# Attention over parameter tokens, then a gated feed-forward layer: the order of the attention chunks and the place of the halo among them

**Profiler page.** The page is one execution under the profiler, slowest core; times in us unless marked ns, Lnnn a source line. Parts: engine busy times, 40 slices in busy tenths (PEclk is TensorE's granted clock), DMA queues, the critical chain, the costliest instruction groups (busy, mean ns, idle before and its releaser), DMA issues.

```text
span 1264.7 us, 18811 instructions; the slowest of 8 cores (1260.0 to 1264.7 us)
## 1 busy us (share of the span) xinstructions
PE 1226.7 (97%) x5990; PEld 582.0 (46%) x5990; DVE 793.5 (63%) x1360; ACT 418.1 (33%) x579; POOL 318.2 (25%) x350
## 2 busy tenths in 40 slices
PE   3998999999999999999999999999999999999996
PEld 1443554554645544444444444444444444444442
DVE  4770397785876867843863674387357666665633
ACT  1330331422423324322322332231144344433442
POOL 3000403314123032032103102211324433443333
PEclk9999999999999999999999999999999999999998
DMA  8998513312224051243123203225963444434231
GB/s 179 194 172 147 168 33 82 119 34 86 82 59 134 9 118 50 84 101 125 42 51 110 99 10 100 92 77 82 202 176 130 136 128 120 139 129 120 87 129 67
DMA packets 95153, 132.86 MB, mean 105 GB/s; under 512 B 67520, under 2 KB 67520, under 8 KB 92240
## 3 DMA queue, kind: packets, MB, share of 16 engines
q1 hardware_dynamic: 91600, 107.54, 29.1%
q0 software_dynamic: 3168, 23.07, 10.9%
q10 hardware_dynamic: 288, 1.05, 0.3%
HBM read 96.48 MB, written 42.21 MB: 110 GB/s over the span
## 4 chain that ended last, share of the span: by engine, by line
PE 97%; DVE 1%; DMA 1%; issue 0%; another core or an unknown queue 0%; POOL 0%; ACT 0%; DVEq 0%; POOLq 0%; ACTq 0%
PE ps_s L506 35%; PE ps_o L553 34%; PE ps_v L630 9%; PE ps_k L600 9%; PE ps_r L615 9%; PE ps_e L553 1%; DMA xr<-xin 1%; DVE st L770 0%; DVE st L771 0%; PE ps_o L485 0%; POOL x1b L474 0%; ACT zb L726 0%; DVE zb L957 0%; ACT gT L693 0%
## 5 line engine op out<-in xcount | busy, mean ns | idle before, releaser
L506 PE MATMUL ps_s<-ln1T,K_sb 128*128 128x512 bf16 (+2 forms) x2304 | 446.4, 357 | 2.5 <-ACT gT L693 1.4
L553 PE MATMUL ps_o<-V_sb,gT 128*128 128x512 bf16 x1984 | 433.1, 379 | 4.5 <-DMA V_sb<-vv 3.4
L506 PEld LDWEIGHTS ps_s<-ln1T,K_sb 128*128 128x128 bf16 x2304 | 225.8, 98 | 222.0 <-issue 5.6
L553 PEld LDWEIGHTS ps_o<-V_sb,gT 128*128 128x128 bf16 x1984 | 193.3, 98 | 236.7 <-issue 5.7
L693 ACT ACTIVATE gT<-ps_s 128x512 bf16<-128x512 f32 (+2 forms) x288 | 158.3, 550 | 280.0 <-PE ps_s L506 279.8
L861 DVE TENSOR_TENSOR tmp<-gT 128x512 f32<-128x512 bf16 (+2 forms) x279 | 188.4, 676 | 71.5 <-ACT gT L693 56.0
L869 DVE TENSOR_TENSOR acc<-acc,tmp 128x512 f32<-128x512 f32 (+2 forms) x279 | 177.0, 634 | 0.9
L393 POOL TENSOR_TENSOR st<-st,half 128x1 f32<-128x1 f32 x62 | 44.3, 715 | 429.4 <-DVE st L823 339.2
L630 PE MATMUL ps_v<-Wv_sb,kaT 128*128 128x512 bf16 x512 | 115.7, 379 | 0.0
L615 PE MATMUL ps_r<-Wr_sb,xrT 128*128 128x512 bf16 x512 | 115.7, 379 | 0.0
L600 PE MATMUL ps_k<-xkT,Wk_sb 128*128 128x512 bf16 x512 | 111.8, 379 | 0.0
(11 more groups left out here) (94 smaller groups left out, 691.2 us busy)
## 6 DMA issues: line engine op xcount, KB each, us to landing
x1s<-yb SPq DMA_DIRECT2D x32, 512.0 KB, 3.0
x1b<-x1s SPq DMA_DIRECT2D x32, 512.0 KB, 3.2
out<-x1b SPq DMA_DIRECT2D x32, 512.0 KB, 2.7
xr<-xin SPq DMA_DIRECT2D x31, 512.0 KB, 4.9
xa<-xin SPq DMA_DIRECT2D x27, 512.0 KB, 5.8
ln2d<-ln2b SPq DMA_DIRECT2D x33, 256.0 KB, 2.2
K_sb<-kT POOLq DMA_DIRECT2D x8, 1024.0 KB, 35.3
V_sb<-vv POOLq DMA_DIRECT2D x8, 1024.0 KB, 82.6
```

Of the source, the lines that this page charges most:

```text
L506: i = pe.matmul(ps_s[use % 3][:, 0:COLS[c]], K_sb[:, o + d * 512:o + d * 512 + 128], ln1T[:, d * 512:d * 512 + COLS[c]], start=(d == 0), s ...
L553: i = pe.matmul(bank[:, h * 512:(h + 1) * 512], gT[:, s * 512 + o:s * 512 + o + 128], V_sb[:, s * D + h * 512:s * D + (h + 1) * 512], star ...
```

**Starting point.**

- time, median of 3 runs: 1268.85 us (1267.53 to 1271.22)
- the profiled execution: time, span: 1265.8 us, 1264.7 us
- spans of the 8 cores: 1260.0 to 1264.7 us
- TensorE busy: 1226.7 us (97%)
- VectorE, ScalarE, GpSimd busy: 793.5, 418.1, 318.2 us

**Task.**

```python
x = x + LN(attn(LN(x)))            # x: (4, 8192, 1024)
x = x + LN(ffn(LN(x)))

def attn(inputs):                  # K, V: (4096, 1024) parameter tokens
    g = gelu(inputs @ K.T)
    return (g / norm(g, axis=-1) * sqrt(4096)) @ V

def ffn(x):
    x_prev = x shifted by one token, zeros in front
    xr = mu_r * x + (1 - mu_r) * x_prev
    xk = mu_k * x + (1 - mu_k) * x_prev
    r = sigmoid(xr @ W_r.T)
    return r * (square(relu(xk @ W_k.T)) @ W_v.T)
```

**Modification.** The second chunk becomes one of four tiles, and the run of four chunks of three tiles begins one place later; the halo's columns go to chunk 2 and its sums to chunks 2 to 5. Chunk 0 still prepares four first layer norms for chunk 1: those of four tiles instead of three tiles and the halo. All else follows from these constants.

```diff
-TILES = [4, 3, 3, 3, 3, 4, 4, 4, 4]
-HALO = 1
-HV = 4
+TILES = [4, 4, 3, 3, 3, 3, 4, 4, 4]
+HALO = 2
+HV = 5
```

**Estimate beforehand.** TensorE was taken to bound the kernel where the change acts. The GELU wait's -1.4 us and the longer transpose's +0.7 us summed to about -0.7 us, so 1268.2 us, range 1264.8 to 1271.8 us.

**After the run.** New time over old: 0.9979, so close to no change.

| | before | after |
|---|---|---|
| time, median of 9 runs | 1268.55 us | 1266.2 us |
| ratio, undisturbed runs | | 0.9979 (0.9969 to 0.9989) |
| the profiled execution: time, span | 1265.8, 1264.7 us | 1266.2, 1265.1 us |
| in it, from chunk 1's first score to the feed-forward layer, cores 0 to 3 | 778.27 to 778.29 us | 776.71 us |
| the same, cores 4 to 7 | 778.25 to 778.30 us | 777.61 to 779.99 us |

A forecast was written before the change was run, and what follows sets the result against it.

The forecast's parts named there:

- Only two waits: TensorE between 82.6 and 700 us: only waits of 3.4 us for the last values and 1.4 us for a GELU can answer.
- TensorE's wait of 1.4 us for a GELU: Start of chunk 2: the GELU comes late behind chunk 1's second layer norm; the wait was expected to go, -1.4 us.
- The reason given for it: Chunk 1: VectorE reads the first attention tile late, behind five halo sums and row sums, and takes chunk 0's left-over tiles.
- the two left-over tiles of chunk 0: Load on chunk 1 besides the halo; moving the halo one chunk on was to separate the two loads.
- The fourth value tile of chunk 1: Chunk 1 after the change: claimed to give it slack; no size of its own.
- The longer transpose of chunk 1's fourth layer-norm tile: Before chunk 1: 128 rows instead of 16 delay the last values, perhaps 1.5 us with the lower clock; half counted, +0.7 us.

**Why the prediction was right.**

The forecast was 1268.2 us, a change of 0.7 us that would not count, with 0.84 for a time within 0.3%. The kernel before took 1268.55 us and the changed one 1266.2 us, inside the range and within 0.3%. The gain was larger than forecast, and its interval (ratio 0.9969 to 0.9989) is clear of zero. The range was 7 us wide, three times the gain, so that the time lay in it says less than the trace does.

- **Only two waits can answer, since the matmuls stay the same: held.** From chunk 1's first score to the feed-forward layer core 0 took 778.27 us before and 776.71 us after, and cores 1 to 3 the same to 0.02 us. These 1.56 us are, to 0.02 us, all in one place: the scores of the chunk behind the one with the halo's columns (the halo is the extra token, whose sums of values VectorE takes), 43.18 us before and 41.60 us after.
- **TensorE's wait of 1.4 us for a GELU goes: held, and it is the main cause.** It cost 1.56 us: 1.40 us of standing still, and the rest in slower matmuls behind it (37.86 us for 232 of them, where 256 take 41.60 us without the wait). It came from two loads of VectorE in one chunk. VectorE stood idle for 7.86 us until chunk 0's last tile had its residual, and only then began its squares; and behind the squares five halo sums stood ahead of the attention statistics. With the halo sums of that chunk left out, the wait vanished and the mean span of the eight cores fell by 1.68 us; with the statistics of chunk 0's last tile taken later, so that the idle time vanished and the sums stayed, the wait vanished and it fell by 1.74 us. Either load alone left TensorE without a wait. The change puts them in different chunks and gains 1.51 us on the same chip.
- **The reason given for it was half told.** The forecast named the halo sums and the two left-over tiles of chunk 0 as the loads, the tiles as if their work counted. Their statistics are some 4 us of work; what mattered more was that VectorE waited in order for the second of them, with squares ready behind it. The fourth value tile of chunk 1, which the forecast counted as slack, was not needed: with three tiles in chunk 1 the wait vanished too, by leaving the sums out or by moving the statistics.
- **The longer transpose of chunk 1's fourth layer-norm tile delays the last values and costs half of 1.5 us: the overlap was wrong.** The estimate took 229 KB at the 175 GB/s of the stage up to 115.8 us and let half of it delay the values. But the transpose is issued behind the end of TensorE's wait for the last values: in the kernel before, on core 3, that wait ended at 119.03 us and the transpose was issued at 119.44 us. With just this transpose lengthened in the kernel before, it was so on all eight cores; the mean span over ten runs grew by 0.16 us, less than the error of 0.2 us, and the time did not move clear of its interval (0.9965 to 1.0020). Without this term, the sum would have been -1.4 us.
- **What remains.** The medians fell by 2.4 us in both series, the trace by 1.56 us. Both intervals hold 1.56 us, and the mean of the eight spans shows 1.5 us, so no second gain is shown. But in all three kernels that lose the wait the median time of the slowest core fell by 0.5 to 0.8 us more than the mean span. Behind chunk 1's start no core shows more than the 1.56 us, and ahead of it each profile holds one execution only, so whether this rest is scatter of the start-ups stays open.

The Trainium skill, Perfetto Trace Analysis, section Optimization Strategy, says to find the gaps on the most contended engine and then what semaphore they wait for and who updates it. The trace agrees: VectorE is busy 63% of the span and yet, by its order, made the one gap of TensorE over a microsecond, 1.4 us, between chunk 1's start and the feed-forward layer.

**What to carry to other kernels.**

When one engine is busy 97% of the time, look at the few waits that it still has, and follow each back through the engines' program orders: half of the cause here was an engine that is busy 63% and waited in order, in front of work that was ready. A wait that needs two delays at once can be removed by moving either; test each by itself before choosing the larger edit. Before charging a transfer's bytes to a wait, look whether it is issued ahead of that wait's end. Where the start-up scatters more than the effect, measure the stretch behind it, or the mean over the cores.

**What the runs showed of the hardware.**

In one series of the changed kernel cores 4 to 7 had a granted clock of 0.990 to 0.993 over the span. In its profile, core 7 stood at 0.98 of the upper of the two levels (1.2 and 2.4 GHz) in the scores of four chunks in a row, 42.3 to 42.5 us instead of 41.60 us for those of 384 columns, while the values of the same chunks kept their time (12.09 us for 56 matmuls on core 7 as on core 0). On the slowest core this cost 3.28 us (779.99 against 776.71 us), more than the change gained. In another series the same program showed 0.996 to 0.997 on these cores in its profile. What lowered the clock is not shown.

A transpose of 112 rows more, 229 KB, issued when the last loads of values had landed, moved the mean span by 0.16 us, less than the error of 0.2 us.
